# Picks, gathered rows and new values of a batched attention phase, buffered and ordered anew

## The chip, the cores and the metric

The kernel runs on one core of a Trainium2 chip. Its time is the device time of one execution in microseconds (us). The core has a matrix engine (TensorE, PE in the profile, with its weight loads as PEld), VectorE (DVE), ScalarE (ACT), GpSimd (POOL) and SyncE (SP), which issues most DMAs. Each engine runs its own list of instructions in order; semaphores order the engines against one another, and a DMA raises a semaphore when its data has landed.

## The reference, cut to what matters

The model is a stack of four residual steps over x of 32 batches x 100 rows x 512: a summary attention, a mixture of experts, an attention over a context, and a block-quantized feed-forward. The change lies in the third step, which also ends the second: the rows of x2 are made there from the two picked expert rows.

```python
gathered = expert_out[sorted_e, pos]
out_flat = jnp.zeros((T * K, H), x.dtype).at[order].set(gathered)
y = (out_flat.reshape(T, K, H) * topk_w[..., None]).sum(axis=1)
...
q = jnp.einsum('bsd,ed->bse', x, wq)
k_new = jnp.einsum('bsd,ed->bse', x, wk)
v_new = jnp.einsum('bsd,ed->bse', x, wv)
k = jnp.concatenate([k_cache, k_new], axis=1)
v = jnp.concatenate([v_cache, v_new], axis=1)
scores = jnp.einsum('bqd,bkd->bqk', q, k) * scale
attn = jax.nn.softmax(scores, axis=-1)
out = jnp.einsum('bqk,bkd->bqd', attn, v)
return jnp.einsum('bqd,ed->bqe', out, wo)
...
x = x + jnp.tanh(g_xattn[1]) * _L1_xattn_ref(_layernorm(x, axis=-1), mask, ctx_2048, ctx_2048, wq, wk, wv, wo)
```

Keys and values of the cache are the context itself (361 rows of 512 a batch); the 100 new rows come behind them. The mask is empty.

## The kernel before

The phases run one after another: summary, routing, experts, attention, quantized feed-forward. Here only `attention_phase` matters. It treats 32 batches b of 100 rows, in groups of four (NB = 4, GR = 8 groups). Float32 data is split into a high and a low bf16 half, HI and LO, and each product is made of three matmuls.

For a batch there is first the making of its rows, which runs AHEAD = 5 batches in front of the attention. SyncE loads the picks (two expert slots and two weights per row, 1.6 KB, line 1448) and the row part (200 KB, line 1449) into `pick[k]` and `xin[k]`, two buffers each (k = b mod 2), and both raise the semaphore `xin_in[k]`. GpSimd's `fetch` waits for that semaphore and for `x2_done` of the batch before, and issues two indirect DMAs (line 1557), which gather the expert rows into `fetched`, one buffer. VectorE's `gathered` (line 1661) adds them to the row with their weights, which raises `x2_done`; `moments` takes mean and variance (1667, 1669); GpSimd's `norm` makes 1/std, called rstd (458, 460); VectorE's `norm` writes the normed row `xn[k]` (1676), which TensorE turns (1776) and ScalarE and VectorE copy to `xgT` as halves. SyncE sends the x2 row to DRAM (1455). The gathers of the first four batches go to buffers borrowed from other tensors.

Then there is the attention. TensorE does, in the iteration of batch b: the attention product of b-1 (`attend`, 1820), the scores of b (`score`, 1834, 361 keys of the context from `KT` and 100 new ones), the output product of b-1 (1847), the turn of the probabilities (1858), the turn of the rows of b+4, and the new values of b+1 (1802). After every fourth batch it does the projections of the next group (1790). ScalarE rounds the context row to the high halves of V (1604), GpSimd subtracts to get the low halves (`values`, 1546), and SyncE's three transposing DMAs (`turn_keys`, 1477) turn V into `KT`. `KT` is one buffer, so the transposes of b+1 wait for the scores of b; the transposes of each third wait for its low halves. The new values leave their bank through `new_values_hi` (ScalarE, 1599) and `new_values_lo` (VectorE, 1694) into `Vn[k]`, in the iteration in which TensorE made them.

The order on each engine is that in which the code issues. In GpSimd's iteration b it is `values(b+1)`, `norm(b+5)`, `fetch(b+6)`. In SyncE's it is: x2 send of b+4, the transposes of b+1, the context load of b+3, the x3 send of b-1, the loads of b+6 (picks and row), a wait until the x3 send is written, the load of the residual row.

Of the kernel before, what the change touches and what calls it, by code (L numbers as in the profile page):

```python
# [13 lines left out]
P = 128  # L14
# [1343 lines left out]
def attention_phase(nc, g, ctx, xs_d, pick_d, eout_d, x2_d, x3_d):  # L1358
# [14 lines left out]
    with ExitStack() as es:  # L1373
# [3 lines left out]
        def sem(name):  # L1377
# [4 lines left out]
        Vn = [sb(f"Vn{k}", [S, 2, D], BF16) for k in range(2)]  # L1382
# [4 lines left out]
        lead_pick = [sb(f"lead_pick{n}", [S, 4], U32) for n in range(2)]  # L1387
# [3 lines left out]
        xn = [sb(f"axn{k}", [S, D]) for k in range(2)]  # L1391
        xgT = [sb(f"xgT{k}", [P, 2, DC, NB * S], BF16) for k in range(2)]
        qT, nkT = sb("qT", [P, 2, DC, NB * S], BF16), sb("nkT", [P, 2, DC, NB * S], BF16)
        first = [fetched[:, :, :], V[1][0:S, 0:2, :, :].rearrange("p r h d -> p (r h d)").bitcast(F32).rearrange(
            "p (e d) -> p e d", e=2)] + [
# [8 lines left out]
        xres_in, x3_out, got = sem("xres_in"), sem("x3_out"), sem("got")  # L1404
# [13 lines left out]
        def normed(t, i, more=0):  # L1418

            ahead, place = divmod(i + AHEAD + more, NB)  # L1420
            return not (isinstance(t, int) and t + ahead >= GR)

# [10 lines left out]
        def rows_of(n, k):  # L1433
            return (lead_x[n - 2], lead_pick[n - 2]) if not beyond(n, NB) and n >= 2 else (xin[k][:, :], pick[k])

        def rows_in(n, k):

            if beyond(n, NB):
                return xin_in[k], dma_count(n - 2, k, 32)
            return (xin_in[k], 32) if n < 2 else (lead_in[n - 2], 32)  # L1440

        with nc.Block() as block:
            @block.sync
            def _(sp):
                def load_xin(n, k):
                    row, picks = rows_of(n, k)
                    signal = rows_in(n, k)[0]
                    sp.dma_start(picks[:, :], pick_d[bass.ds(n * S, S), :]).then_inc(signal, 16)
                    sp.dma_start(row, xs_d[bass.ds(n * S, S), :]).then_inc(signal, 16)

                def send_x2(n, k):
                    sp.wait_ge(x2_done, n + 1)
                    apart(sp)
                    signal = x2_out[k] if beyond(n, NB) or n < 2 else lead_out[n - 2]
                    sp.dma_start(x2_d[bass.ds(n * S, S), :], rows_of(n, k)[0]).then_inc(signal, 16)
# [25 lines left out]
                for n in range(NB):  # L1481
                    load_xin(n, n % 2)
# [3 lines left out]
                for n in range(2):  # L1486
                    sent(n, n)
                    sp.wait_ge(xn_done, n + 1)
# [5 lines left out]
                for n in range(2, NB):  # L1494
                    sent(n, n % 2)
                sp.wait_ge(xn_done, NB)
# [4 lines left out]
                def part(t, _):  # L1501
                    for i in range(NB):
# [27 lines left out]
            def _(pool):  # L1530
# [18 lines left out]
                def fetch(n, k):  # L1549
                    pool.wait_ge(*rows_in(n, k))  # L1550
                    apart(pool)
                    if beyond(n, NB):
                        pool.wait_ge(x2_done, n)
                        apart(pool)
                    place, signal = (fetched, got) if beyond(n, NB) else (first[n], first_got[n])
                    for e in range(2):
                        pool.indirect_dma_start(place[:, e, :], None, eout_d,  # L1557
                                                bass.IndirectOffsetOnAxis(ap=rows_of(n, k)[1][:, e:e + 1], axis=0),
                                                bounds_check=E * CAP - 1, oob_is_err=False
                                                ).then_inc(signal, 16)  # L1560
                for n in range(NB):
                    fetch(n, n % 2)
# [619 lines left out]
```

## Time and profile before

| | us |
|---|---|
| Median of 3 runs (lowest to highest) | 2291.71 (2290.38 to 2292.29) |
| The profiled execution: its time | 2289.16 |
| Its span | 2287.4 |
| TensorE, VectorE, GpSimd, ScalarE busy | 1991.1, 1457.6, 800.7, 578.5 |
| Mean granted TensorE clock | 0.94 |

The span runs from the first to the last instruction; the time of an execution has a little around it. The busy times are sums over all phases, and the phases have different limits: the attention phase is the stretch from about 874 to 1475 us. The granted clock is the share of full speed (2.4 GHz) that the chip let TensorE have; 0.5 is 1.2 GHz.

### The profile page before, as it was taken

The numbers are of one execution on the slowest core, as the hardware profiler recorded it, in microseconds if no ns is written. First come the engines' busy times: TensorE is split into PE (matmuls) and PEld (weight loads), VectorE is DVE, ScalarE is ACT, GpSimd is POOL, SyncE is SP. The second block draws the span as 40 slices with busy tenths as digits, with TensorE's granted clock in tenths as the row PEclk, the third lists the DMA queues.
The fourth block names the chain that finished last, engine by engine and source line by source line (L and its number), as shares of the span: only waits on it lengthen the run. The fifth ranks groups of instructions, "written<-read, shape, count | busy, mean of one in ns | idle before, by whom it ended". The sixth has DMA issues, their size and how long they took to land. (4 is left out here: it accounts for less than half of the span.)

```text
span 2287.4 us, 35853 instructions
## 1 busy us (share of the span) xinstructions
PE 1991.1 (87%) x12227; PEld 1128.6 (49%) x12303; DVE 1457.6 (64%) x2430; ACT 578.5 (25%) x1085; POOL 800.7 (35%) x632
## 2 busy tenths in 40 slices
PE   6862898899799993889888898689999999999998
PEld 1221445645477772566566666434444444444443
DVE  8967667774278884444454444367777777777774
ACT  1112122312156661332233322211111111111110
POOL 4545433342023224333333333123333333333332
PEclk9995899999899997999899999899999999999999
DMA  8746242212177775565666565423323323222322
GB/s 276 243 124 238 91 139 74 101 64 71 59 248 246 252 250 134 117 152 157 165 153 147 149 161 134 104 46 66 73 60 69 73 65 73 64 66 62 73 60 51
DMA packets 363336, 282.85 MB, mean 124 GB/s; under 512 B 249766, under 2 KB 274342, under 8 KB 363248
## 3 DMA queue, kind: packets, MB, share of 16 engines
q1 hardware_dynamic: 353104, 260.12, 42.1%
q0 software_dynamic: 10144, 21.53, 3.1%
q8 instruction: 59, 0.97, 0.2%
q14 instruction: 29, 0.24, 0.0%
HBM read 166.68 MB, written 62.70 MB: 100 GB/s over the span
## 5 line engine op out<-in xcount | busy, mean ns | idle before, releaser
L2127 PE MATMUL bank<-gateT,xqT 128*128 128x512 bf16 x1150 | 266.4, 381 | 26.9 <-DMA xqT<-mxb 20.8
L2127 PE MATMUL bank<-upT,xqT 128*128 128x512 bf16 x1200 | 275.3, 379 | 0.0
L2139 PE MATMUL bank<-downT,mhT 128*128 128x512 bf16 x1200 | 269.0, 381 | 6.6 <-DMA mhT<-hb 6.6
L2127 PEld LDWEIGHTS bank<-gateT,xqT 128*128 128x128 bf16 x1200 | 117.5, 98 | 167.7 <-DMA xqT<-mxb 20.8
L2008 POOL TENSOR_TENSOR hq<-hr,hscale 128x1024 f32<-128x1024 f32 x50 | 95.6, 1911 | 292.9 <-DVE hr L2089 292.9
L2139 PEld LDWEIGHTS bank<-downT,mhT 128*128 128x128 bf16 x1200 | 117.8, 98 | 150.0 <-DMA mhT<-hb 7.1
L2127 PEld LDWEIGHTS bank<-upT,xqT 128*128 128x128 bf16 x1200 | 117.4, 98 | 141.6
L2079 DVE TENSOR_TENSOR hraw<-mact,bank 128x512 f32<-128x512 f32 x100 | 68.4, 684 | 128.7 <-ACT mact L2042 128.7
L1790 PE MATMUL bank<-xgT,wT 128*128 128x400 bf16 x768 | 135.9, 338 | 8.9 <-DVE qT L1689 7.6
L1546 POOL TENSOR_TENSOR V<-arow,V 128x512 bf16<-128x512 f32 (+1 forms) x96 | 109.1, 1167 | 92.6 <-ACT V L1604 92.0
L2042 ACT ACTIVATE mact<-bank 128x512 f32<-128x512 f32 x100 | 59.4, 594 | 322.3 <-PE bank L2127 322.3
L1330 PE MATMUL bank<-xsT,gu 128*128 128x256 bf16 (+1 forms) x1152 | 131.0, 276 | 0.9 <-DVE xsT L1254 0.8
L1834 PE MATMUL bank<-KT,qT 128*100 128x361 bf16 x384 | 86.9, 392 | 50.2 <-DMA KT<-V 50.2
L2011 POOL TENSOR_TENSOR hb<-hq,hb 128x1024 bf16<-128x1024 f32 x50 | 106.4, 2129 | 64.8 <-ACT hb L2038 64.8
L1330 PEld LDWEIGHTS bank<-xsT,gu 128*128 128x128 bf16 (+1 forms) x1152 | 117.2, 107 | 17.1 <-issue 6.2
L942 PE MATMUL bank<-xT,gs 128*128 128x384 bf16 (+3 forms) x720 | 114.4, 311 | 9.8 <-DVE hs L770 8.8
L1557 POOL DMA_INDIRECT fetched<-eout_d,apick x58 | 65.8, 1135 | 144.5 <-DMA xin<-xs_d 120.8
L942 PE MATMUL bank<-xT,us 128*128 128x384 bf16 (+3 forms) x720 | 111.4, 306 | 0.0
L1790 PEld LDWEIGHTS bank<-xgT,wT 128*128 128x128 bf16 x768 | 75.5, 99 | 68.5 <-DVE qT L1689 10.4
L958 PE MATMUL bank<-ds_,hsT 128*128 128x512 bf16 (+1 forms) x440 | 104.6, 389 | 1.5 <-issue 0.6
L396 PE MATMUL bank<-crow,wcol 128*4 128x512 f32 (+1 forms) x192 | 92.5, 634 | 11.5 <-DVE wcol L332 11.5
L2038 ACT ACTIVATE hb<-hq 128x1024 bf16<-128x1024 f32 x50 | 52.8, 1055 | 182.6 <-POOL hq L2008 182.6
(255 smaller groups left out, 3515.5 us busy)
## 6 DMA issues: line engine op xcount, KB each, us to landing
crow<-in_ctx SPq DMA_DIRECT2D x32, 512.0 KB, 4.8
arow<-in_ctx SPq DMA_DIRECT2D x32, 512.0 KB, 4.0
gu_raw<-in_L_ffn_w_gate SPq DMA_DIRECT2D x16, 704.0 KB
gu_raw<-in_L_ffn_w_up SPq DMA_DIRECT2D x16, 704.0 KB, 6.1
slots_d<-zeros SPq DMA_DIRECT2D x4, 2048.0 KB
xs<-slots_d SPq DMA_DIRECT2D x16, 512.0 KB, 4.2
down_raw<-in_L_ffn_w_down SPq DMA_DIRECT2D x16, 512.0 KB, 4.5
eout_d<-eo SPq DMA_DIRECT2D x32, 256.0 KB, 2.1
```

The lines of the kernel that those rows point to most:

```text
L396: ins = pe.matmul(bank[0][0:4, :], wcol[0:rows, r, m, :], crow[m][0:rows, r, :], start=m == 0 and r == 0, stop=m == 3 and r == 2)
L942: ins = pe.matmul(bank[2 * (q % 2) + v][0:rows_, 0:tn * P].rearrange("r (t q) -> r t q", q=P), w_[:, w, c, i0:i0 + rows_], xT[:, t0:t0 + t ...
L958: ins = pe.matmul(bank[4 + j % 3][:, :], hT[0:rows_, a, c, j * P:(j + 1) * P], ds_[0:rows_, w, c, :], start=n == 0, stop=n == 17)
L1330: ins = pe.matmul(bank[(k + m) % 2][0:rows, u * CAP:(u + 1) * CAP], gu[k][:, w, u, c, i0:i0 + rows], xsT[k][:, a, c, :], start=n == 0, sto ...
L1546: pool.tensor_tensor(V[k][0:rows, r, LO, :], crow[k][0:rows, r, :], V[k][0:rows, r, HI, :], ALU.subtract).then_inc(v_lo, 1)
L1790: ins = pe.matmul(bank[4 + q % 2][:, 0:NB * S], wT[:, h, c, w, (q % DC) * P:(q % DC + 1) * P], xgT[u][:, a, c, :], start=n == 0, stop=n == 11)
L1834: ins = pe.matmul(bank[0][0:S, at:at + n_], qT[:, a, c, i * S:(i + 1) * S], rhs, start=n == 0, stop=n == 11)
L2008: pool.tensor_tensor(blocks(hq[j][:, :]), blocks(hr[:, :]), wide(hscale[:, :], MXB), ALU.mult).then_inc(hdq_done, 1)
L2011: pool.tensor_tensor(hb[j][:, LO, :], hq[j][:, :], hb[j][:, HI, :], ALU.subtract).then_inc(hq_lo, 1)
L2079: dve.tensor_tensor(hraw[:, v * D:(v + 1) * D], act_g[v][:, :], bank[2 + v][:, :], ALU.mult).then_inc(h_done, 1)
L2127: ins = pe.matmul(bank[2 * u + v][:, :], xqT[k][:, a, c, :], w[:, h, c, i0:i0 + D], start=n == 0, stop=n == 11)
L2139: ins = pe.matmul(bank[6 + k][:, :].rearrange("p (r q) -> p r q", r=4), hT[j][:, a, c, :], downT[:, h, 2 * j + c // 4:16:4, c % 4, :], sta ...
```

## The change

Four things change. The picks have four buffers and four semaphores of their own and are loaded eight batches ahead of their use in the attention, three ahead of their row, in SyncE's order ahead of the waits of the row load. `fetched` is double, so that the gathers of batch n wait for the picks and for `x2_done` of batch n-2, where they waited for picks, row and batch n-1; in GpSimd's iteration they move ahead of `norm`. `Vn` and `xn` are single; ScalarE and VectorE copy the new values of b in iteration b, where it was the values of b+1. At the start of the phase the gathers of batches 4 and 5 move ahead.

```diff
-        pick = [sb(f"apick{k}", [S, 4], U32) for k in range(2)]
+        pick = [sb(f"apick{n}", [S, 4], U32) for n in range(NB)]
...
-        fetched = sb("fetched", [S, 2, D])
+        fetched = [sb(f"fetched{k}", [S, 2, D]) for k in range(2)]
...
+        def gather(n, k):
+
+            if beyond(n, NB):
+                return fetched[k], got[k], dma_count(n - NB, k, 32)
+            return first[n], first_got[n], 32
...
+                def load_pick(n, at):
+                    sp.dma_start(pick[at[1]][:, :], pick_d[bass.ds(n * S, S), :]).then_inc(pick_in[at[1]], 16)
...
                 for n in range(NB):
+                    load_pick(n, (0, n))
+                for n in range(NB):
                     load_xin(n, n % 2)
...
+                        if inside(b + AHEAD + 3, B):
+                            n, _, at = ahead(t, i, AHEAD + 3)
+                            load_pick(n, at)
                         if inside(b + AHEAD + 1, B):
                             sent(b + AHEAD - 1, k)
                             sp.wait_ge(xn_done, b + AHEAD)
...
-                def fetch(n, k):
-                    pool.wait_ge(*rows_in(n, k))
+                def fetch(n, k, at):
+                    pool.wait_ge(pick_in[at[1]], at[0] * 16 + 16)
                     apart(pool)
                     if beyond(n, NB):
-                        pool.wait_ge(x2_done, n)
+                        pool.wait_ge(x2_done, n - 1)
...
                 for n in range(2):
                     norm(n, n)
+                    fetch(n + NB, n, (1, n))
                 values(0, 0)
-                for n in range(2, NB):
+                for n in range(2, NB + 1):
                     norm(n, n % 2)
-                fetch(NB, 0)
-                norm(NB, 0)
-                fetch(NB + 1, 1)
...
                             values(b + 1, 1 - k)
-                        if normed(t, i):
+                        if inside(b + AHEAD + 1, B):
+                            fetch(*ahead(t, i, AHEAD + 1))
+                        if inside(b + AHEAD, B):
                             norm(b + AHEAD, 1 - k)
-                            if normed(t, i, 1):
-                                fetch(b + AHEAD + 1, k)
...
-                def new_values_hi(b, k):
+                def new_values_hi(b):
                     act.wait_ge(vn_ps, b + 1)
-                    act.activation(Vn[k][:, HI, :], bank[2][0:S, :], ACT.Copy).then_inc(vn_hi, 1)
+                    if beyond(b, 1):
+                        act.wait_ge(oT_ps, b)
+                    act.activation(Vn[:, HI, :], bank[2][0:S, :], ACT.Copy).then_inc(vn_hi, 1)
...
                             values_hi(b + 1, 1 - k)
+                        new_values_hi(b)
                         act.wait_ge(nmax_done, b + 1)
...
-                        if not (last_of(t, GR) and i == NB - 1):
-                            new_values_hi(b + 1, 1 - k)
...
-                    if beyond(n, 2):
-                        dve.wait_ge(x_ps, n - 1)
+                    if beyond(n, 1):
+                        dve.wait_ge(x_ps, n)
...
+                        new_values_lo(b)
-                        if inside(b + AHEAD - 1, B) and beyond(b, 1):
+                        if inside(b + AHEAD - 1, B):
                             norm(b + AHEAD - 1, k)
...
-                        if not (last_of(t, GR) and i == NB - 1):
-                            new_values_lo(b + 1, 1 - k)
-                        if normed(t, i):
-                            gathered(b + AHEAD, 1 - k)
+                        if inside(b + AHEAD, B):
+                            gathered(*ahead(t, i, AHEAD))
```

GpSimd in the loop of the phase, before, from one batch's low halves of V to the next ones. V is the value tile, arow the context row, arstd the 1/std, fetched<-eout_d a pair of gathers.

```order
L1546 TENSOR_TENSOR V<-arow,V 128x512
L1545 REGISTER_ALU
L1546 TENSOR_TENSOR V<-arow,V 105x512
L1539 REGISTER_ALU
L458 TENSOR_SCALAR arstd<-amv 100x1
L46 REGISTER_ALU
L460 TENSOR_TENSOR arstd<-arstd,apower 100x1
L1550 ISA
L1557 DMA fetched<-eout_d,apick 100x512 x2
L1545 ISA
L1546 TENSOR_TENSOR V<-arow,V 128x512
```

The same place now:

```order
L1559 TENSOR_TENSOR V<-arow,V 128x512
L1558 REGISTER_ALU
L1559 TENSOR_TENSOR V<-arow,V 105x512
L1570 DMA fetched<-eout_d,apick 100x512 x2
L1552 REGISTER_ALU
L458 TENSOR_SCALAR arstd<-amv 100x1
L46 REGISTER_ALU
L460 TENSOR_TENSOR arstd<-arstd,apower 100x1
L1558 ISA
L1559 TENSOR_TENSOR V<-arow,V 128x512
```

The gathers stood between the 1/std and the next low halves; they now follow the low halves directly, and the 1/std is what stands ahead of the next ones.

VectorE in an iteration, before, from the subtraction of pT's low half to the next batch's maximum. Vn are the new values, xres the residual row, anmax the maximum.

```order
L1750 TENSOR_TENSOR pT<-bank,pT 105x200
L1681 TENSOR_TENSOR xgT<-bank,xgT 128x4x100
L1712 SCALAR_TENSOR_TENSOR xres<-bank,grinv,xres 100x512
L1694 TENSOR_TENSOR Vn<-bank,Vn 100x512
L1661 SCALAR_TENSOR_TENSOR xin<-fetched,apick,xin 100x512 x2
L1667 BN_STATS astats<-xin 100x6
L1669 BN_AGGR amv<-astats 100x2
L1699 TENSOR_TENSOR oT<-bank,oT 128x400
L1739 TENSOR_REDUCE anmax<-bank 100x1
L1742 TENSOR_SCALAR anmax<-anmax 100x1
L1676 TENSOR_SCALAR axn<-xin,amv,arstd 100x512
```

The same place now:

```order
L1756 TENSOR_TENSOR pT<-bank,pT 105x200
L1688 TENSOR_TENSOR xgT<-bank,xgT 128x4x100
L1719 SCALAR_TENSOR_TENSOR xres<-bank,grinv,xres 100x512
L1668 SCALAR_TENSOR_TENSOR xin<-fetched,apick,xin 100x512 x2
L1674 BN_STATS astats<-xin 100x6
L1676 BN_AGGR amv<-astats 100x2
L1706 TENSOR_TENSOR oT<-bank,oT 128x400
L1744 TENSOR_REDUCE anmax<-bank 100x1
L1747 TENSOR_SCALAR anmax<-anmax 100x1
L1701 TENSOR_TENSOR Vn<-bank,Vn 100x512
L1683 TENSOR_SCALAR axn<-xin,amv,arstd 100x512
```

The subtraction of Vn left its place ahead of the gathered rows and stands now between the maximum and the normed row.

GpSimd at the start of the phase, from the last gathers of the first four batches to V(0) and the third 1/std, before. The buffers have their numbers here; apick3 and lead_pick1 hold the picks of batch 3.

```order
L1557 DMA nkT<-eout_d,lead_pick1 100x512 x2
L458 TENSOR_SCALAR arstd<-amv 100x1
L460 TENSOR_TENSOR arstd<-arstd,apower 100x1
L458 TENSOR_SCALAR arstd<-amv 100x1
L460 TENSOR_TENSOR arstd<-arstd,apower 100x1
L1546 TENSOR_TENSOR V0<-arow0,V0 128x512 x2
L1546 TENSOR_TENSOR V0<-arow0,V0 105x512
L458 TENSOR_SCALAR arstd<-amv 100x1
L460 TENSOR_TENSOR arstd<-arstd,apower 100x1
```

The same place now:

```order
L1570 DMA nkT<-eout_d,apick3 100x512 x2
L458 TENSOR_SCALAR arstd<-amv 100x1
L460 TENSOR_TENSOR arstd<-arstd,apower 100x1
L1570 DMA fetched0<-eout_d,apick0 100x512 x2
L458 TENSOR_SCALAR arstd<-amv 100x1
L460 TENSOR_TENSOR arstd<-arstd,apower 100x1
L1570 DMA fetched1<-eout_d,apick1 100x512 x2
L1559 TENSOR_TENSOR V0<-arow0,V0 128x512 x2
L1559 TENSOR_TENSOR V0<-arow0,V0 105x512
L458 TENSOR_SCALAR arstd<-amv 100x1
L460 TENSOR_TENSOR arstd<-arstd,apower 100x1
```

The gathers of batches 4 and 5 stand now ahead of the 1/std of batch 1 and ahead of the low halves of V(0).

## Rows read from the trace of the kernel before

**Rows 1.** The page: its first line.

```profile
span 2287.4 us, 35853 instructions
```

**Rows 2.** Stretches: us, busy time (instructions) by engine, granted clock, DMA share, GB/s.

```profile
core 0: us, PE busy (x) PEld busy (x) DVE busy (x) ACT busy (x) POOL busy (x), PEclk, DMA share, GB/s
933.56:1427.14 493.58, 436.17 (x3573) 303.16 (x3572) 227.66 (x470) 151.43 (x337) 175.78 (x190) 0.93 0.63 152
1146.59:1157.03 10.44, 10.44 (x109) 7.90 (x107) 6.19 (x12) 4.35 (x10) 3.38 (x3) 1.00 0.56 129
1157.03:1171.17 14.14, 10.60 (x109) 7.91 (x106) 9.07 (x20) 6.41 (x14) 7.24 (x9) 0.96 0.67 156
1171.17:1186.87 15.70, 13.44 (x105) 9.67 (x105) 6.92 (x15) 4.35 (x10) 5.99 (x7) 0.82 0.71 178
1186.87:1217.60 30.73, 28.71 (x200) 18.19 (x201) 10.98 (x22) 6.33 (x14) 9.13 (x10) 0.94 0.59 152
1400.43:1427.14 26.71, 26.71 (x200) 17.33 (x201) 8.83 (x18) 6.32 (x14) 3.10 (x3) 1.00 0.52 122
1427.14:1457.42 30.28, 30.28 (x305) 22.66 (x303) 11.20 (x27) 11.87 (x27) 10.15 (x9) 1.00 0.59 134
```

**Rows 3.** Waits, 933 to 1428: us in total, times, longest.

```profile
PE bank L1834 <- DMA KT<-V: 50.2, 14, 4.4
POOL fetched L1557 <- DMA xin<-xs_d: 120.8, 22, 7.6
```

**Rows 4.** In order of time, batch 11: start, duration, instruction [idle before <- releaser].

```profile
1100.36 0.29 SPq L1449 DMA_DIRECT2D xin<-xs_d  x1
1103.15 1.24 PE L1834 MATMUL bank<-nkT,qT 128*100 128x100 bf16 x12
1105.59 1.23 POOL L1557 DMA_INDIRECT fetched<-eout_d,apick  x1 [6.38 <-DMA xin<-xs_d]
1108.22 3.38 POOL L1546 TENSOR_TENSOR V<-arow,V 128x512 bf16<-128x512 f32 x3
1109.46 5.17 SPq L1477 DMA_TRANSPOSE KT<-V  x3
1116.56 3.86 PE L1834 MATMUL bank<-KT,qT 128*100 128x361 bf16 x12 [3.64 <-DMA KT<-V]
```

**Rows 5.** In order of time, VectorE, ScalarE and GpSimd around 1157.

```profile
1153.78 0.74 DVE L1712 SCALAR_TENSOR_TENSOR xres<-bank,grinv,xres 100x512 f32<-100x512 f32 x1
1155.71 0.69 DVE L1694 TENSOR_TENSOR Vn<-bank,Vn 100x512 bf16<-100x512 f32 x1 [1.19 <-ACT Vn L1599]
1157.62 1.66 ACT L1604 ACTIVATE V<-arow 128x512 bf16<-128x512 f32 x3
1159.33 0.57 POOL L460 TENSOR_TENSOR arstd<-arstd,apower 100x1 f32<-100x1 f32 x1
```

**Rows 6.** In order of time, SyncE's queue.

```profile
1121.04 0.31 SPq L1455 DMA_DIRECT2D x_d<-xin  x1
...
1149.38 4.07 SPq L1477 DMA_TRANSPOSE KT<-V  x3
1154.91 0.31 SPq L1513 DMA_DIRECT2D x_d<-xres  x1
1160.09 0.31 SPq L1455 DMA_DIRECT2D x_d<-xin  x1
```

**Rows 7.** The tile KT: DMA from issue to landing.

```profile
DMA to landing us min/median/max: 2.9/3.3/5.1
```

**Rows 8.** In order of time, TensorE, batch 15.

```profile
1186.87 3.57 PE L1834 MATMUL bank<-KT,qT 128*100 128x361 bf16 x12 [2.26 <-DMA KT<-V]
```

**Rows 9.** In order of time, the start of the phase.

```profile
893.22 3.95 DVE L1661 SCALAR_TENSOR_TENSOR arow<-qT,lead_pick,arow 100x512 f32<-100x512 f32 x2
907.11 5.99 PE L1790 MATMUL bank<-xgT,wT 128*128 128x400 bf16 x24 [1.29 <-DVE xgT L1681]
917.10 14.04 PE L1790 MATMUL bank<-xgT,wT 128*128 128x400 bf16 x72 [4.00 <-DVE qT L1689]
```

More of the change, by code:

```diff
@@ L1416, in attention_phase @@
         wo_ps, x3_done = sem("wo_ps"), sem("x3_done")
-        def normed(t, i, more=0):
-            ahead, place = divmod(i + AHEAD + more, NB)
-            return not (isinstance(t, int) and t + ahead >= GR)
         def beyond(b, n):
@@ L1431, in dma_count, with ahead, row_of, row_in @@
             return b * (each // 2) + (each if k == 0 else each // 2)
-        def rows_of(n, k):
-            return (lead_x[n - 2], lead_pick[n - 2]) if not beyond(n, NB) and n >= 2 else (xin[k][:, :], pick[k])
-        def rows_in(n, k):
-            if beyond(n, NB):
-                return xin_in[k], dma_count(n - 2, k, 32)
-            return (xin_in[k], 32) if n < 2 else (lead_in[n - 2], 32)
+        def ahead(t, i, more):
+            quotient, place = divmod(i + more, NB)
+            return t * NB + i + more, place % 2, (t + quotient, place)
+        def row_of(n, k):
+            return lead_x[n - 2] if not beyond(n, NB) and n >= 2 else xin[k][:, :]
+        def row_in(n, k):
+            if beyond(n, NB):
+                return xin_in[k], dma_count(n - 2, k)
+            return (xin_in[k], 16) if n < 2 else (lead_in[n - 2], 16)
+        def gather(n, k):
+            if beyond(n, NB):
+                return fetched[k], got[k], dma_count(n - NB, k, 32)
+            return first[n], first_got[n], 32
         with nc.Block() as block:
@@ L1444, in _ @@
             def _(sp):
+                def load_pick(n, at):
+                    sp.dma_start(pick[at[1]][:, :], pick_d[bass.ds(n * S, S), :]).then_inc(pick_in[at[1]], 16)
                 def load_xin(n, k):
[L1446 to L1449, printed above, removed]
+                    sp.dma_start(row_of(n, k), xs_d[bass.ds(n * S, S), :]).then_inc(row_in(n, k)[0], 16)
                 def send_x2(n, k):
@@ L1487, in _ @@
                     sent(n, n)
+                    load_pick(n + NB, (1, n))
                     sp.wait_ge(xn_done, n + 1)
@@ L1495, in _ @@
                     sent(n, n % 2)
+                for n in range(2, NB):
+                    load_pick(n + NB, (1, n))
                 sp.wait_ge(xn_done, NB)
@@ L1649, in _, with gathered @@
                 st = Steps(dve, dve_c)
-                def gathered(n, k):
-                    dve.wait_ge(*rows_in(n, k))
-                    place = fetched if beyond(n, NB) else first[n]
-                    if beyond(n, NB):
-                        dve.wait_ge(got, n * 32 + 32 - NB * 32)
-                    else:
-                        dve.wait_ge(first_got[n], 32)
-                    row, picks = rows_of(n, k)
-                    weights = picks[:, 2:4].bitcast(F32)
+                def gathered(n, k, at):
+                    dve.wait_ge(*row_in(n, k))
+                    place, signal, count = gather(n, k)
+                    dve.wait_ge(signal, count)
+                    row, weights = row_of(n, k), pick[at[1]][:, 2:4].bitcast(F32)
                     for e, done in enumerate((first_done, x2_done)):
@@ L1715, in _ @@
                 for n in range(NB):
-                    gathered(n, n % 2)
+                    gathered(n, n % 2, (0, n))
                     moments(n, n % 2)
@@ L1818, in attend @@
                                 cols = slice(c * P, (c + 1) * P)
-                                keys = Vn[k][:, h, cols] if r == 3 else V[k][0:rows, r, h, cols]
+                                keys = Vn[:, h, cols] if r == 3 else V[k][0:rows, r, h, cols]
                                 ins = pe.matmul(bank[1][:, c * S:(c + 1) * S], keys, pT[0:rows, a, r, :],
```

34 lines of the change are left out of this document (15 added, 19 removed).

## The prediction

> **What bounds the kernel now.** I read the stretches first, then the waits, then two batches in order of time, then the start of the phase. Times are microseconds; b is a batch, S(b) the start of its scores on TensorE (line 1834). The span is 2287.4 [rows 1]; the profiled execution took 2289.16, 1.8 more, and the median of the runs is 2291.71, 2.55 above that execution. Only the attention phase is touched. From the first scores (933.56) to those of batch 28 (1427.14) there are 493.58 us for seven groups of four batches, 70.5 a group, and TensorE is busy for 436.17 of them at a mean granted clock of 0.93 [rows 2]. One group, batches 12 to 15, is cut at its score starts: 10.44, 14.14, 15.70 and 30.73 (the last holds the projections of the next group). The first is TensorE without a hole at clock 1.00; the second and third hold holes, and the clock is 0.82 in the third. Two references for work without holes: 26.71 for an interval with projections (batch 27 to 28, clock 1.00), and 30.28 for the three intervals of the last group, which fetches nothing (10.09 each) [rows 2]. A group that never waited would be 3 x 10.44 + 26.71 = 58.03, and seven of them 406.2: at most 87.4 can be won there.
>
> The waits say where the holes come from: the scores waited 14 times, 50.2 us in all, for the transposed keys KT; GpSimd's gathers waited 22 times, 120.8 us, for the DMA of the row buffer [rows 3]. The rest of the 87.4, about 37, is the slow clock behind the holes: in the held-up batch 11 the twelve key matmuls take 3.86 [rows 4].
>
> The order of time joins the two [rows 4]. SyncE issues the load of row 15 at 1100.36; it lands 5.2 later, and only then, at 1105.59, does GpSimd issue the two gathers of batch 15, because picks and row share one semaphore. Behind the gathers in GpSimd's order stand the low halves of V(11) (line 1546), from 1108.22; the transposes that need them start at 1109.46; the last lands at 1116.56, and the scores start after a hole of 3.64. The scores before had ended at 1104.39 (1103.15 + 1.24), 5.1 ahead of the transposes. A wait for a row that the gather does not need is thus on the path of two batches in four.
>
> **The change part by part.** *Picks of their own, loaded early; gathers behind V.* The gathers of b+6 now wait for picks loaded three batches before, and for x2_done of batch b+4, which VectorE finished a batch earlier, since `fetched` is double. GpSimd's order in a batch becomes V(b+1), gathers(b+6), rstd(b+5). Nothing ahead of V waits for a DMA any more; rstd waits for VectorE. In the packed batch 13 (scores from 1157.03) it ended at 1159.90, while ScalarE's high halves began at 1157.62 [rows 5]: V at 1159.9.
>
> *New values copied out a batch later.* This takes VectorE's subtraction (0.69, line 1694) from between the residual add and the gathered rows. The add ended at 1154.52 (1153.78 + 0.74), and the copy waited for ScalarE until 1155.71 [rows 5], to end at 1156.40. So gathered rows, statistics and rstd come about 1.8 earlier, rstd at some 1158.1, and V can start with ScalarE's first half (1158.3). Its first low half is then ready near 1159.5, before the transposes may start: 2.8 after the scores' start (1149.38 in [rows 6] less 1146.59), or 1159.8. In its new place the copy stands behind the maximum, in an idle time of VectorE while exp and the output matmuls run; ScalarE's half stands ahead of exp, behind the high halves (1157.62 + 1.66 = 1159.28), before exp's bias is ready. Cost nothing, by that cover; uncovered it would be 0.69 + 0.6 = 1.3 a batch. The single `xn` is read by TensorE a batch before it is rewritten: nothing either.
>
> *SyncE.* The pick load moves ahead of the row's waits; the count of issues in a batch is the same. A turn of SyncE's queue, from a first transpose to the end of the x2 send, is 1149.38 to 1160.40 = 11.0 in the packed batch and 1109.46 to 1121.35 = 11.9 in batch 11 [rows 4, 6]. Most of its last 5.5, from 1154.91, is a wait for the x3 row to be written. This becomes the second bound: now the transposes come later than SyncE is ready, but the period of 10.44 is shorter than the turn.
>
> *Landing.* From first transpose to scores 7.1 in batch 11, with gathers in flight beside it [rows 4]; clean it would be 4.07 for the issues, less the last one's 1.3, and 2.9 to 3.3 to land [rows 6, 7], 5.8. The gathers now fly beside the transposes in every batch, so I take 7.1 for each.
>
> The Trainium skill (DMA: Bandwidth & Descriptors, Issuing engines are not separate DMA queues) says that transfers issued from any engine run on the same 16 DMA engines and interleave; its section Queues, rings and completion order adds that a semaphore increment lands only after the earlier writes of its DMA engine, across queues. By the trace that overlap went with 7.1 against 5.8, which agrees; carried to its end the rule gives rival C.
>
> *Sum for a group.* Put S(0) = 0. Transposes(1) start at 2.8, S(1) = 10.44. SyncE is ready for transposes(2) at 2.8 + 11.9 = 14.7; they land at 21.8, against 20.9 by TensorE: a hole of 0.9. Transposes(3) at 26.6 land at 33.7, against 21.8 + 10.44 = 32.2: a hole of 1.5. Then 26.7 with projections: 60.4. With 11.4 for the turn and 6.3 for the landing it would be 58.6; I take 60.4, since the rows with gathers beside the transposes gave it. I assume that such holes leave the clock at 1.00; behind a hole of 2.26 they still took 3.57, near the 3.86 of batch 11 [rows 8], but that hole came after another. Seven groups: 422.8, so 70.8 less than 493.6.
>
> *The start of the phase* gets longer. GpSimd's order was gathers 0 to 3, rstd 0 and 1, V(0), rstd 2 and 3. Now gathers(4), which need x2_done of batch 2, stand ahead of rstd 1, and gathers(5), which need batch 3, ahead of V(0) and rstd 2. From 897.2 (third row gathered, 893.22 + 3.95 [rows 9]) the chain is gathers 2.7, rstd 1.0, normed row 1 and a low half 1.2, gathered row 3 1.6, gathers 2.7, V(0) 3.5 (the pair took 2.63 and V 3.38 in [rows 4]; VectorE's operations are counted at 0.55 to 0.75, as in [rows 5]), rstd 1.0, then the normed rows 2 and 3 with their turns and halves 5.0: 915.9, against 907.11 for the first projection before [rows 9]: +8.8. In return VectorE no longer waits for gathers(4) ahead of the projections' halves, where TensorE lost 4.00 [rows 9]. The first gathers, which no longer wait for rows, may give back 1. Sum +3.8; ends +1.5 and +8.8.
>
> Total: 2289.2 - 70.8 + 3.8 = 2222.2 for an execution like the profiled one, 2224.7 for the median.
>
> **Rivals.** *A, no hole is left.* The turn hides and landings stay at 5.8: 406.2, and 2291.7 - 87.4 + 1.5 = 2206. For it: the last group runs at 10.09 with the same transposes; against it: that group has no gathers, and its DMA share is already 0.59 [rows 2]. *B, SyncE's turn binds harder.* A busier DMA system draws out the wait for the x3 row, and 11.9 becomes 13.5: transposes(2) at 16.3 and (3) at 29.8, S(3) = 36.9, and the scores run slow again, +2.4: 66.0 a group, 31.6 won, 2264. For it: DMA share 0.67 and 0.71 in the long intervals [rows 2], 0.80 if their work goes into 33 us; against it: 0.59 of 30.73 is 18 us of transfers, so backlog runs off beside the projections. *C, slower.* The gathers hold up every landing: they start as V ends, some 2 after the first transpose, issue for 2.6 and land 3.3 to 4 later, and with what this takes from the transposes 9.5 comes out. Then each of three intervals is slow scores 5.0 (3.86 and 1.24 with a little overlap [rows 4]) + 0.2 + 9.5 = 14.7, the last 26.7 + 3.5: 74.3, +26.6 in seven groups, +3.8 at the start: 2322. It decides from about 8.5 of landing on; batch 11 had 7.1. *D, no change*: the wait for x3 takes the place of the one removed in full, which needs a turn of 15.5.
>
> **Numbers.** Forecast (holes of 0 to 3 us, 2207 to 2247) 0.76; A 0.05; B 0.13; D 0.02; C 0.04. A measurement of this kernel tells 0.2% from no change. A and B are faster too: faster 0.94, same 0.02, slower 0.04. Range 2205 to 2256: forecast, A and the nearer half of B.
>
> **What would show it.** GpSimd's wait for the row is gone, and its gathers follow V at once. The scores' wait for KT falls from 50.2 to about 17; score starts lie 10.4, 11.4, 11.9 and 26.7 apart; the clock over the seven groups is 0.98 or more. The projections start near 915, the first scores near 937. Wrong would be transposes starting over 2 us after the scores' end for want of V, a turn of SyncE above 13, a landing above 8, or slow scores in spite of short holes.

## The result, and the profile after

The kernel with the change takes 2274.98 us (median, 2273.69 to 2276.34), the kernel before 2291.18 (2290.38 to 2292.29): a ratio of 0.9929 with an interval of 0.9912 to 0.9946. It is faster by 0.7%, 16 us, where 67 were forecast (2224.7, range 2205 to 2256). The mechanism that was to gain came about. One that was thought of as a rival took about half of it back (35 of the 67, by run e4 below), and a wait that was not foreseen stands behind it.

The stretches of the changed kernel answer to [rows 2]; columns as there. The first is the seven groups from the first scores to those of batch 28, the last four are the intervals of batches 12 to 15.

```profile
core 0: us, PE busy (x) PEld busy (x) DVE busy (x) ACT busy (x) POOL busy (x), PEclk, DMA share, GB/s
936.67:1411.32 474.65, 425.30 (x3573) 297.50 (x3572) 224.17 (x470) 146.14 (x333) 173.41 (x189) 0.95 0.73 158
1143.26:1153.69 10.43, 10.43 (x108) 7.89 (x106) 7.25 (x15) 4.24 (x10) 5.64 (x5) 1.00 0.62 111
1153.69:1169.47 15.78, 10.61 (x109) 7.92 (x106) 7.81 (x16) 6.78 (x15) 10.58 (x12) 0.99 0.91 187
1169.47:1181.70 12.23, 12.09 (x105) 8.77 (x105) 6.19 (x14) 1.80 (x6) 2.44 (x3) 0.88 0.98 225
1181.70:1211.25 29.55, 27.44 (x201) 17.83 (x202) 11.52 (x23) 8.15 (x18) 7.06 (x9) 0.98 0.74 140
```

The seven groups take 474.65, 18.9 less than before; 422.8 were forecast. TensorE gives 10.9 of this in busy time (clock 0.95 for 0.93) and 8.1 in idle time. The new reading is the DMA share: 0.91 and 0.98 in the two middle intervals, 0.67 and 0.71 before. For the same bytes 0.73 x 474.65 = 346 us of the DMA engines are filled, where it was 0.63 x 493.58 = 311: the same transfers last longer.

The waits from 930 to 1420 answer to [rows 3]: us in total, times, longest.

```profile
POOL V L1559 <- ACT V L1617: 144.5, 23, 23.3
PE bank L1838 <- DMA KT<-V: 44.2, 13, 6.4
POOL fetched L1570 <- issue: 12.8, 52, 0.3
```

GpSimd's wait for the row (120.8 before) is gone; its gathers wait for nothing but their issue. Yet the scores still wait 13 times for `KT`, 44.2 in all, and the longest wait has grown from 4.4 to 6.4. The reason stands in the order of time of batches 12 to 14, answering to [rows 4, 6]: start, duration, engine, instruction.

```profile
1146.05 4.07 SPq L1482 DMA_TRANSPOSE KT<-V  x3
...
1148.22 1.18 POOL L1570 DMA_INDIRECT fetched<-eout_d,apick  x1 [0.19 <-issue]
...
1149.70 1.07 POOL L1570 DMA_INDIRECT fetched<-eout_d,apick  x1 [0.30 <-issue]
...
1151.89 0.31 SPq L1523 DMA_DIRECT2D x_d<-xres  x1
...
1153.69 2.01 PE L1838 MATMUL bank<-KT,qT 128*100 128x361 bf16 x12
...
1154.99 3.39 POOL L1559 TENSOR_TENSOR V<-arow,V 128x512 bf16<-128x512 f32 x3 [0.30 <-ACT V L1617]
...
1155.54 0.72 PE L1838 MATMUL bank<-nkT,qT 128*100 128x100 bf16 x12
...
1158.57 1.17 POOL L1570 DMA_INDIRECT fetched<-eout_d,apick  x1 [0.19 <-issue]
...
1158.65 0.29 SPq L1536 DMA_DIRECT2D xres<-x_d  x1
...
1159.18 0.31 SPq L1460 DMA_DIRECT2D x_d<-xin  x1
...
1159.72 7.28 SPq L1482 DMA_TRANSPOSE KT<-V  x3
...
1160.05 1.07 POOL L1570 DMA_INDIRECT fetched<-eout_d,apick  x1 [0.31 <-issue]
...
1169.47 3.49 PE L1838 MATMUL bank<-KT,qT 128*100 128x361 bf16 x12 [5.17 <-DMA KT<-V]
1169.62 1.18 POOL L1570 DMA_INDIRECT fetched<-eout_d,apick  x1 [0.20 <-issue]
...
1173.52 0.31 SPq L1460 DMA_DIRECT2D x_d<-xin  x1
1174.06 5.44 SPq L1482 DMA_TRANSPOSE KT<-V  x3
```

The first third of V(14) is ready near 1156.2 (a low half of 128x512 takes 1.16), the last at 1158.4, and the scores ended at 1156.3, but SyncE gets to the transposes only at 1159.72, since the x3 row sent at 1151.89, behind two gathers, was written only by 1158.6. From the x3 send to the x2 send it is 7.3 (1159.18 - 1151.89); in [rows 6] it was 5.2. Then the second gather is issued 0.3 behind the first transpose, and the issue of the three takes 7.28, not 4.07. The scores start 9.75 after the first transpose, behind a hole of 5.17, and run slow. The next transposes, at 1174.06, have their first gather 4.4 ahead of them, and the scores follow after 7.64.

The 14 scores of the phase that had any hole for `KT` sort by this distance. In eight the first gather was issued between 2.0 ahead of the first transpose and 1.2 behind it: 8.9 to 11.9 from first transpose to scores, mean 10.0. In six it was issued 2.2 to 4.4 ahead: 7.2 to 9.4, mean 7.9.

The start of the phase answers to [rows 9]; the line is the first projection:

```profile
915.90 1.49 PE L1794 MATMUL bank<-xgT,wT 128*128 128x400 bf16 x4 [1.29 <-DVE xgT L1688]
```

The first projection starts at 915.90, as forecast, and the first scores at 936.67 (forecast 937, before 933.56). With the 0.8 that the rest lost the account closes: +3.1 - 18.9 + 0.8 = -15.0, from 2289.16 to 2274.15 in the profiled executions.

### The profile page after: what moved, and what is told of

Same layout as the page of the kernel before. It is cut to its first block and busy times, and to the rows that moved or that the text cites. A ratio compares the mean times of both kernels' runs of the same rounds, so it can differ in the third digit from the quotient of the medians.

```text
span 2272.4 us, 35937 instructions
## 1 busy us (share of the span) xinstructions
PE 1986.0 (87%) x12303; PEld 1122.4 (49%) x12303; DVE 1451.4 (64%) x2430; ACT 574.6 (25%) x1085; POOL 798.3 (35%) x632
## 5 line engine op out<-in xcount | busy, mean ns | idle before, releaser
L2131 PE MATMUL bank<-gateT,xqT 128*128 128x512 bf16 x1200 | 277.6, 381 | 24.2 <-DMA xqT<-mxb 20.3
L1838 PE MATMUL bank<-KT,qT 128*100 128x361 bf16 x384 | 79.4, 367 | 44.3 <-DMA KT<-V 44.2
L942 PEld LDWEIGHTS bank<-xT,gs 128*128 128x128 bf16 (+1 forms) x720 | 71.3, 102 | 47.9 <-issue 15.0
```

The costliest lines, as they stand in the source:

```text
L942: ins = pe.matmul(bank[2 * (q % 2) + v][0:rows_, 0:tn * P].rearrange("r (t q) -> r t q", q=P), w_[:, w, c, i0:i0 + rows_], xT[:, t0:t0 + t ...
L1838: ins = pe.matmul(bank[0][0:S, at:at + n_], qT[:, a, c, i * S:(i + 1) * S], rhs, start=n == 0, stop=n == 11)
L2131: ins = pe.matmul(bank[2 * u + v][:, :], xqT[k][:, a, c, :], w[:, h, c, i0:i0 + D], start=n == 0, stop=n == 11)
```

## The experiments

The theories have letters of their own, not those of the prediction's rivals: A, gathers in flight beside the transposes hold them up, by their form (many separate rows) or by their bytes (A1 and A2); B, the volume of all transfers together; C, SyncE's turn with its wait for the x3 row. "Stretch" is the seven groups from the first scores to those of batch 28, "intervals" the mean of the four between the score starts of a group, "KT" TensorE's wait for the keys in that phase. The kernel before took 2286 to 2292 (medians 2289.17 beside e1 to e4, 2292.38 beside e5 to e8, 2286.29 beside e9 to e12), and the ratio is to the kernel before beside the run. It moved by 6 between these groups, so a small difference between runs of two groups is read from the ratios.

| kernel | median | ratio | first scores | stretch | intervals | KT |
|---|---|---|---|---|---|---|
| before | 2291.18 | 1 | 933.56 | 493.6 | 10.4 14.6 16.2 29.4 | 50.2 |
| after | 2274.98 | 0.993 | 936.67 | 474.7 | 11.1 14.8 14.1 27.8 | 44.2 |
| e1 | 2234.41 | 0.976 | 936.18 | 432.7 | 10.4 11.4 12.7 27.4 | 20.0 |
| e2 | 2248.17 | 0.982 | 935.94 | 451.4 | 11.2 13.8 12.2 27.3 | 31.4 |
| e3 | 2255.25 | 0.985 | 937.81 | 454.4 | 10.3 13.8 12.1 28.7 | 2.9 |
| e4 | 2239.95 | 0.979 | 936.85 | 440.0 | 10.3 11.2 12.8 28.5 | 5.6 |
| e5 | 2251.91 | 0.983 | 930.45 | 457.2 | 10.4 13.6 13.0 28.4 | 25.1 |
| e6 (one execution) | 2247.22 | - | 933.56 | 452.3 | 10.4 13.4 13.4 27.4 | 29.0 |
| e7 | 2248.65 | 0.981 | 933.61 | 455.1 | 10.3 14.0 11.6 29.2 | 0 |
| e8 | 2230.14 | 0.973 | 930.08 | 435.2 | 10.4 12.7 12.2 26.9 | 22.4 |
| e9 | 2261.47 | 0.989 | 931.95 | 468.5 | 11.0 14.2 14.2 27.6 | 43.6 |
| e10 | 2248.59 | 0.983 | 929.78 | 453.5 | 10.3 13.7 12.6 28.1 | 0.7 |
| e11 | 2229.88 | 0.974 | 930.76 | 438.1 | 10.6 11.1 13.0 27.8 | 14.8 |
| e12 | 2234.36 | 0.977 | 930.03 | 441.1 | 10.3 11.4 12.6 28.7 | 4.9 |

**e1, small gathers.** The same gathers at the same place, from batch 4 on with rows of 64 bytes.

```diff
+                    wide_ = 16 if beyond(n, NB) else D
-                        pool.indirect_dma_start(place[:, e, :], None, eout_d,
+                        pool.indirect_dma_start(place[:, e, 0:wide_], None, ...
```

> The changed kernel with its gathers from batch 4 on cut to 64 bytes a row in place of 2 KB (the rows added are then wrong data; 400 KB a batch less to move, the same instructions). Theory A, the gathers that now fly beside the transposes hold them up: from first transpose to scores falls from 7.3-11.9 us to 6.5 or less, the scores' waits for KT fall from 44 us to under 15, time 2225-2235. Theory B, the DMA engines are simply full in the three intervals without projections (DMA share 0.91 and 0.98 in two of them), so bytes decide: 16% of the bytes less gives part of the gain, 2250-2260. Theory C, SyncE's turn (13.4-14.1 us) decides through its waits: little change, 2265-2275.

Measured 2234.41, ratio 0.9764 (0.9745 to 0.9784). The scores that had to wait started 7.2 after the first transpose on average, 9.2 in the changed kernel. So 40 us of the 50 that are missing hang on what the gathers move. The time is the one that theory A gave; its 6.5 and its wait under 15 (20.0 here) were not reached.

**e2, small context loads.** The gathers whole; the context loads of SyncE carry 128 of 512 columns from batch 4 on (the first of the two loads is shown).

```diff
+                    part_ = 128 if beyond(b, 4) else D
-                    sp.dma_start(crow[k][:, 0:2, :], row[0:256, :].rearrange("(c p) d -> p c d", p=P)
+                    sp.dma_start(crow[k][:, 0:2, 0:part_], row[0:256, 0:part_].rearrange("(c p) d -> p c d", p=P)
```

> The changed kernel with the context loads from batch 4 on cut to 128 of 512 columns (the rest of each row keeps older data): 540 KB a batch less to move, in rows of 512 bytes. Theory A: the context load does not run beside the transposes, so they still take over 8.5 us from first transpose to scores where gathers fly with them, and the time stays above 2262. Theory B: more bytes gone than with the small gathers, so more gain than there: 2225-2240. Theory C: the write of x3 stands behind the context load, the turn gets some 1.5 shorter: 2255-2262.

Measured 2248.17, ratio 0.9824 (0.9805 to 0.9844). It takes 540 KB out of a batch, e1 400 KB, and gains 27 where e1 gains 41; the waits that stay are as long as ever (10.4 from first transpose to scores). Volume counts, but not volume alone: theory B as the only cause falls. Neither range held: A had asked for more than 2262, B for 2225 to 2240.

**e3, gathers behind the norm.** The order of before on GpSimd, all else of the change kept.

```diff
-                        if inside(b + AHEAD + 1, B):
-                            fetch(*ahead(t, i, AHEAD + 1))
                         if inside(b + AHEAD, B):
                             norm(...)
+                        if inside(b + AHEAD + 1, B):
+                            fetch(*ahead(t, i, AHEAD + 1))
```

> The changed kernel with GpSimd's order of before (V, 1/std, gathers), still with early picks and double gathered rows. Theory A: the gathers then start about 1 us after the scores and delay V by 2.6, the transposes start some 2 to 3 us later than now but see less of the gathers: landings of 6.5-8, time 2262-2275, about as now. Theory B: the same bytes, 2275. Theory C: transposes later than SyncE is ready, 2275-2285.

Measured 2255.25, ratio 0.9852 (0.9835 to 0.9868). Its order of time around one turn:

```profile
1102.95 1.17 POOL L1570 DMA_INDIRECT fetched<-eout_d,apick  x1 [0.44 <-issue]
...
1104.43 1.07 POOL L1570 DMA_INDIRECT fetched<-eout_d,apick  x1 [0.31 <-issue]
1105.53 3.38 POOL L1559 TENSOR_TENSOR V<-arow,V 128x512 bf16<-128x512 f32 x3
...
1108.27 4.96 SPq L1482 DMA_TRANSPOSE KT<-V  x3
```

The same gathers are issued 5.3 and 3.8 ahead of the next transposes, and the wait for the keys falls from 44.2 to 2.9. The place decides that wait. All three theories had forecast 2262 or more. What is left is a new wait, for the normed row:

```profile
PE bank L1780 <- DVE axn L1683: 29.9, 20, 2.3
...
PE bank L1838 <- DMA KT<-V: 2.9, 3, 1.5
```

**e4, gathers behind the landed keys.** The place of the changed kernel, but GpSimd waits ahead of the gathers until the three transposes have landed.

```diff
+                            pool.wait_ge(kT_in, b * 48 + 96)
+                            apart(pool)
                             fetch(*ahead(t, i, AHEAD + 1))
```

> The changed kernel, with GpSimd waiting for the three transposes of b+1 to have landed before it issues the gathers of b+6; everything else as it is. Theory A: no gather beside a transpose, landings of 6.5 or less, time 2235-2250 (1/std comes up to 1 us later for the next V). Theory B: the same bytes in the same intervals, within 5 us of 2275. Theory C: the gathers now fly beside the context load and the x3 write, the turn of SyncE grows by 1: 2275-2285.

Measured 2239.95, ratio 0.9793 (0.9776 to 0.9809), 35 us better than the changed kernel by two lines that add a wait. Its seven groups, and two intervals of one group:

```profile
936.85:1376.81 439.96, 409.52 (x3573) 286.93 (x3572) 256.37 (x470) 148.24 (x333) 177.31 (x189) 1.00 0.72 171
1201.85:1213.29 11.44, 10.82 (x108) 7.96 (x105) 8.32 (x15) 4.37 (x11) 6.62 (x7) 1.00 0.88 205
1213.29:1226.47 13.18, 10.86 (x104) 8.01 (x104) 9.02 (x16) 5.08 (x12) 6.62 (x7) 1.00 0.99 228
```

The DMA share of these intervals is as high as in the changed kernel (0.88 and 0.99), the bytes are the same, and still the scores hardly wait (5.6 in all), and the clock is 1.00. In this kernel a high DMA share does not hurt by itself; it hurts where a transfer that TensorE waits for lies in it. Over the phase the same bytes fill the DMA engines for 0.72 x 439.96 = 317 us, near the 311 of the kernel before and below the 346 of the changed one. The time is inside theory A's range; the scores that still waited started 7.4 after the first transpose, where 6.5 was forecast. The order of time shows the gathers' new place and the price that is left:

```profile
1214.30 1.17 POOL L1570 DMA_INDIRECT fetched<-eout_d,apick  x1 [5.41 <-issue]
1215.78 1.07 POOL L1570 DMA_INDIRECT fetched<-eout_d,apick  x1 [0.30 <-issue]
...
1217.78 3.56 POOL L1559 TENSOR_TENSOR V<-arow,V 128x512 bf16<-128x512 f32 x3
...
1217.83 2.49 DVE L1685 TENSOR_SCALAR axn<-xin,amv,arstd 100x512 f32<-100x512 f32 x1 [0.47 <-POOL arstd L460]
1219.00 2.66 SPq L1482 DMA_TRANSPOSE KT<-V  x2
1220.38 0.56 PE L1782 MATMUL bank<-ident,axn 100*128 100x100 f32 x4 [1.53 <-DVE axn L1685]
```

VectorE's normed row (median 0.55 before and 0.57 after the change) takes 2.49 beside GpSimd's subtractions, and TensorE waits 1.53 for it.

**e5, the early picks alone.** The kernel before with picks in four buffers loaded early and gathers that wait for picks, not rows; `fetched`, `Vn`, the order on GpSimd and the copies stay, `xn` is single (core of the edit).

```diff
-                    pool.wait_ge(*rows_in(n, k))
+                    pool.wait_ge(pick_in[at[1]], at[0] * 16 + 16)
```

> The kernel before with one part of the change: picks in four buffers, loaded three batches ahead, so that the gathers wait for picks and x2_done but not for the row. Gathered rows single, new values and their copies in the old place, GpSimd's order V, 1/std, gathers, the start of the phase as before. If the wait for the row was what held the scores and the move of the new values' copy adds nothing: 2250-2260, as the changed kernel with this order (2255). If the copy's old place ahead of the gathered rows costs its 1.8 us in each interval whose V waits for 1/std and gathers: 2270-2282.

Measured 2251.91, ratio 0.9833 (0.9812 to 0.9854), as forecast for a wait that was on the path. This one part takes 39 us off the kernel before; the whole change takes 16. Its first scores come at 930.45, 3.1 before those of before.

**e6, plain rows.** The changed kernel with each gather replaced by one plain DMA of 100 consecutive rows, issued by GpSimd at the same place (the index is written out simply).

```diff
+                        if beyond(n, NB):
+                            pool.dma_start(place[:, e, :], eout_d[e * S:e * S + S, :]).then_inc(signal, 16)
+                            continue
```

> The changed kernel with its indirect gathers from batch 4 on replaced, at the same place in GpSimd's order, by two plain DMAs of the same 200 KB each (rows 0 to 199 of the experts' output, so the rows added are wrong data). Theory A1, any 400 KB written beside the transposes hold them up: held landings above 8.5 as now, time within 8 us of 2275. Theory A2, it is the gather's many separate rows on the software queue: landings of 7 or less, 2235-2245.

Measured 2247.22 in one execution, about 28 below the changed kernel for the same bytes; e1 lies another 13 below. Some 3 of the 28 are the earlier first scores (933.56 for 936.67); the stretch is 22 shorter, where e1's is 42 shorter. So the form is about half of the effect in the phase and the bytes are the rest, as far as one execution tells; A1's range (within 8 of 2275) is missed clearly, A2's (2245 at most) by 2. The issue on GpSimd is 0.61 for 1.1, and this was not taken apart from the form in the DMA engines.

**e7, a second residual buffer.** e3 with one `fetched`, the start of before, and `xres` double, so that SyncE needs no wait for the x3 row of the batch before.

```diff
-                            sp.wait_ge(x3_out, b * 16)
-                            apart(sp)
+                            if beyond(b, 2):
+                                sp.wait_ge(x3_out[k], dma_count(b - 2, k))
```

> The changed kernel with GpSimd's order of before, gathered rows single and the start of the phase as before, and instead the residual row xres double, so that SyncE no longer waits for the x3 row of the last batch to be written before it loads the next one. Theory C (SyncE's turn decides): the turn falls from 12-14 to 8-9, the transposes start when V is there, 2235-2245. Theory A: V behind the gathers decides when the transposes start, and they start no earlier than now or beside the gathers: 2250-2258.

Measured 2248.65, ratio 0.9812 (0.9793 to 0.9831). e10, which differs from it in this edit alone and has the wait, takes 2248.59 (0.9832, 0.9816 to 0.9849): the intervals overlap. The turn did fall, to 8.1 from 10.6 in e10 (first transposes of a group to the end of the next x2 send, mean), as theory C had it, but not the time, for which C had 2235 to 2245. With the gathers out of the way SyncE's turn does not bind: theory C falls there. Both wait for the normed row instead (32.4 and 27.7).

**e8, all of it.** e7, gathers (here behind 1/std) held as in e4, and the normed row made by ScalarE (scale 1/std, bias -mean/std) in place of VectorE.

```diff
+                            pool.wait_ge(kT_in, b * 48 + 96)
...
-                        if inside(b + AHEAD - 1, B):
-                            norm(b + AHEAD - 1, k)
+                            act.activation(xn[:, :], row_of(n, k), ACT.Identity, scale=rstd[:, k:k + 1],
+                                           bias=nmean[:, k:k + 1]).then_inc(xn_done, 1)
```

> As the run with two xres, with two more edits: GpSimd waits for the transposes of b+1 to have landed before it issues the gathers of b+6 (behind 1/std), and the normed row from batch 4 on is written by ScalarE as rstd*x - mean*rstd (GpSimd makes the second factor), not by VectorE, whose instruction took 2.5 us in place of 0.55 when V ran beside it. If the gathers beside the transposes and that collision are what is left: intervals of 10.4, 11, 12 and 27, 2225-2235. If the gathers then delay V instead: as the run with the wait alone, 2240.

Measured 2230.14, ratio 0.9734 (0.9715 to 0.9753), inside the forecast. The wait for the normed row is gone, but that for the keys is back at 22.4: in the second interval of a group the transposes start 6.3 after the scores (4.4 in e4), 0.1 behind the first low half of V, so here V is what comes late.

**e9, the old start.** The changed kernel with GpSimd's order of before at the start of the phase.

```diff
-                    fetch(n + NB, n, (1, n))
...
+                fetch(NB, 0, (1, 0))
+                norm(NB, 0)
+                fetch(NB + 1, 1, (1, 1))
```

> The changed kernel with the start of the phase as before: the gathers of batches 4 and 5 behind 1/std of batches 2 and 3, V(0) ahead of them. If the new order at the start only costs what the start of the scores shows (936.7 against 933.6 before, and 930.5 in the kernel with the old start and early picks): first scores at 930-931, time 2266-2270 against 2275. If the start shifts the collisions of the first groups instead: outside of that, up to 2280.

Measured 2261.47, ratio 0.9888 (0.9863 to 0.9913). The first scores come 4.7 earlier (931.95), which is the cost of the new start by itself. The groups give another 6.2 (468.5 for 474.7), for which no reason was found; the forecast of 2266 to 2270 was missed by it. The executions spread by 11 us; what there is chance was not settled.

**e10, e5 and the moved copies.** e5 with `Vn` single and the copies a batch later.

```diff
-                        if not (last_of(t, GR) and i == NB - 1):
-                            new_values_lo(b + 1, 1 - k)
+                        new_values_lo(b)
```

> The run with early picks only, and with the new values' copies moved a batch later and single; all else the same (gathered rows single, GpSimd's order V, 1/std, gathers, old start). If the moved copy brings V about 1.8 us earlier where 1/std decides: 2238-2246 against 2252. If what it brings is taken by VectorE's normed row, which then runs beside GpSimd's V and takes 2 us in place of 0.55: 2248-2254.

Measured 2248.59, ratio 0.9832 (0.9816 to 0.9849). By the median this is 3 us below e5, but the kernel before was 6 us lower beside it, and the ratios are the same (0.9833): the moved copies win nothing that these runs can tell. The wait for the keys goes from 25.1 to 0.7, since V comes earlier, but that for the normed row from 3.0 to 27.7: it now falls beside GpSimd's V in most batches.

**e11 and e12, repairs of the changed kernel.** e12 is e4 with the start of before; e11 is e12 with the normed row on ScalarE as in e8. The edits are those of e4, e9 and e8.

```diff
+                            pool.wait_ge(kT_in, b * 48 + 96)
...
-                    fetch(n + NB, n, (1, n))
```

> The changed kernel (gathered rows double) with the old start, the gathers held until the transposes of b+1 have landed, GpSimd's order V, gathers, 1/std, and the normed row from batch 4 on written by ScalarE. Against the run with the held gathers alone (2240): the start gives 6, the holes in front of the turn of the rows (21.7 us) go, and the later V (GpSimd makes one more factor) takes some back: 2220-2232. If the later V takes all of it back: 2234 or more.

> The changed kernel with two edits: the start of the phase as before, and GpSimd waiting for the transposes of b+1 to have landed before it issues the gathers of b+6. If the two add up: 2240 less the 6 of the start, 2232-2236.

Measured 2229.88 (0.9742, 0.9726 to 0.9759) and 2234.36 (0.9771, 0.9755 to 0.9788). The start gives e12 5.6 over e4 (5.0 by the ratios), in line with the 4.7 of e9. ScalarE makes the row in 0.80 in every batch and the wait for it on VectorE (22.2 in e12) is gone. But TensorE now waits 4.9 for ScalarE's row and 14.8 for the keys, so only 4.5 is won. Both times are inside their forecasts. e8 and e11 are the best, about 45 us below the changed kernel and 60 below the one before.

## Why the prediction was wrong

*The row wait was on the path: right.* Freed of it, GpSimd's gathers and V follow at once, and e5 shows that this alone is worth 39 us.

*The landing of 7.1: the step that failed.* It was read off batch 11 as "with gathers in flight beside it". There the gathers had been issued from 1105.59 on, ahead of V and of the transposes at 1109.46 [rows 4]. That the gathers made 5.8 into 7.1 was not shown: in batch 10 of the same trace the gathers stand as far ahead, and the scores follow the first transpose after 5.85.

```profile
1089.83 1.17 POOL L1557 DMA_INDIRECT fetched<-eout_d,apick  x1 [1.37 <-issue]
...
1093.65 4.07 SPq L1477 DMA_TRANSPOSE KT<-V  x3
...
1099.50 3.86 PE L1834 MATMUL bank<-KT,qT 128*100 128x361 bf16 x12 [3.32 <-DMA KT<-V]
```

The change issues the gathers anywhere from 4.4 ahead of the first transpose (1169.62 to 1174.06) to 3.7 behind it (1149.70 to 1146.05), often into the issue of the three. The measured mean over the 13 waits is 9.2, up to 11.9. The prediction had this mechanism as rival C, and with 8.5 as the point from which it decides; it gave it 0.04 because the one row at hand lay below. That row was of another order. e3 and e4, which move the same gathers ahead of the transposes or behind their landing, bring the wait to 2.9 and 5.6, and e1 shows it from the other side.

*SyncE's turn of 11.9: too small, rival B's step.* It is 13.4 (1146.05 to 1159.49) and 14.1 (1159.72 to 1173.83, where the next x2 send ends). Part is the wait for the x3 row, part the issue of the transposes, 7.28 for 4.07. In the changed kernel this turn is on the path: from the second interval of a group on, the transposes start 4.7 to 6.2 after the scores (means by place in the group), where 2.8 suffices in the packed interval, and the first low half of V has then been ready for 4.2 to 4.9; in e4 it has been ready for 0.1 to 0.5. But the gathers are what draws it out: in e4, with nothing changed on SyncE, the turn that starts with a group's first transposes takes 10.6 for 13.3, and with the gathers elsewhere the wait for x3 can go at no gain (e7). Whether it would gain in the changed kernel itself was not tried.

*The clock of 1.00: wrong where the holes are.* Behind 5.17 the twelve key matmuls took 3.49, for 2.01 with no hole, and the clock is 0.88 over that interval. Over the phase the slow scores cost some 17 us. The prediction put all of the 37 that are not waits for the keys down to the slow clock; by [rows 2] 30 of them are busy time (436.17 - 406.2), and 7 are other waits. In e3 and e4 with holes of at most 1.5 ahead of the scores they cost 0.3 and 0.5.

*The sum by intervals.* Forecast 10.44, 11.4, 11.9 and 26.7; measured 11.13, 14.81, 14.07 and 27.79. The excess is 0.7 + 3.4 + 2.2 + 1.1 = 7.4 a group, 52 in seven, which is the whole miss. In the second interval the transposes start 6.2 after the scores where 4.3 was forecast, and the landing takes 8.6 for 7.1; in the third the start is right (4.9 for 4.8) and the landing takes 9.2. e4 has 440.0, so the place of the gathers is 35 of the 52. 17 are left, and e4 waits 21.7 for the normed row, which the prediction did not have.

*The rivals.* C at full price (14.7 for three intervals, 30.2 for the last, 2322) did not come: its middle intervals are right to 0.6, but the first of a group stays at 11.1, and only half of the batches wait at all. B's price was nearer, a turn of 13.5 and 66.0 a group, where 13.3 and 67.8 were measured; but B left the landing at 7.1, so its second interval is 13.0 where 14.8 was measured. Where the prediction leant on the Trainium skill (DMA: Bandwidth & Descriptors, Issuing engines are not separate DMA queues), the trace agrees: GpSimd's gathers and SyncE's transposes delay each other, though different engines issue them. From first transpose to scores it is 9.2 where 7.1 was taken, and the gathers land after 5.6 (median; longest 10.9), where it was 3.9 (5.9) in the kernel before.

*The moved copies: nothing, or 1.8 earlier.* The gain on V is there (keys' wait 25.1 to 0.7 in e10), the cost was missed: VectorE's normed row slides beside GpSimd's V. Net nothing that the ratios show.

*The start: right.* +3.8 forecast, +3.1 measured, first projection 915.9 in both. e9 puts the order of the start alone at 4.7.

Open are how much of the gathers' effect is their form and how much their bytes beyond the one execution of e6, what in the DMA engines draws the transposes out, and what e9 has beyond its earlier start (9 us by the medians, 5 by the ratios).

## What to carry to other kernels

When a wait is taken away, ask where the transfers behind it will now be issued, and whether a transfer that the bounding engine waits for is in flight there; a duration read beside the same transfers in another order need not hold. Such transfers can be placed by a wait of their own: two lines that hold the gathers until the transposes have landed gained 35 us with the same bytes. And try the parts alone: one part of this change beat the whole by 23 us.

## What the runs showed of the hardware

- The normed row on VectorE (100x512 f32) can take several times as long beside GpSimd's subtractions (128x512): it took 0.54 at least, and up to 3.83 in e3 beside them, while three of these took 3.39 in the changed kernel and 3.56 in e4 with the normed row beside them. First e1, where it falls beside them only in part (ns, least, median, most):

```profile
L1685 DVE TENSOR_SCALAR axn<-xin,amv,arstd x28: 536/742/1040, 940.1 to 1346.1; 100x512 f32<-100x512 f32 x28
```

  Next e3, where it stands beside them in most batches:

```profile
L1683 DVE TENSOR_SCALAR axn<-xin,amv,arstd x28: 536/2591/3834, 941.8 to 1369.4; 100x512 f32<-100x512 f32 x28
```

  ScalarE made the same row in 0.80 to 0.82 (e11), beside these subtractions too.

- The issue of a transposing DMA on SyncE (one took 1.22 at least) is drawn out by gathers in flight. The changed kernel:

```profile
L1482 SPq DMA_TRANSPOSE KT<-V x96: 1221/1356/4214, 907.3 to 1436.9; - x96
```

  With gathers of 64-byte rows (e1) the longest is 2.43, held until the landing (e4) 2.15; in the kernel before it was 2.37. Beside plain DMAs of the same bytes (e6, one execution) one took 5.98, so it is not a matter of the gathers' form alone.
